# Two expert layers of a decoder: rows moved by token through an inverse permutation

**Profile.** The page is one execution under the profiler, slowest core; times in us unless marked ns, Lnnn a source line. Parts: engine busy times, 40 slices in busy tenths (PEclk is TensorE's granted clock), DMA queues, the critical chain, the costliest instruction groups (busy, mean ns, idle before and its releaser), DMA issues. The chain is left out here.

```text
span 1794.1 us, 24950 instructions
## 1 busy us (share of the span) xinstructions
PE 1200.6 (67%) x6390; PEld 722.7 (40%) x6413; DVE 1164.1 (65%) x2457; ACT 713.5 (40%) x1687; POOL 804.1 (45%) x710
## 2 busy tenths in 40 slices
PE   3688777788888578886079717999997286110770
PEld 1122222222223445665046505888884155110550
DVE  7779999999996636655123355666656966760232
ACT  2556555556554246651023214565653052000330
POOL 5049888889886246651500171333333601006006
PEclk9899999999999769995579958999976596555995
DMA  4000000000000100006111110000000203001213
GB/s 146 0 1 0 0 0 0 0 0 0 0 0 0 65 1 1 0 1 216 39 48 49 40 40 1 1 0 0 0 1 1 47 0 111 0 0 47 66 56 94
DMA packets 50206, 48.20 MB, mean 27 GB/s; under 512 B 5730, under 2 KB 46434, under 8 KB 48994
## 3 DMA queue, kind: packets, MB, share of 16 engines
q1 hardware_dynamic: 46050, 39.11, 7.0%
q0 software_dynamic: 4096, 8.40, 1.6%
HBM read 30.31 MB, written 17.17 MB: 26 GB/s over the span
## 5 line engine op out<-in xcount | busy, mean ns | idle before, releaser
L604 POOL TENSOR_TENSOR rec_hc<-rec_hst,rec_cb 128x1024 f32<-128x1024 f32 x128 | 301.7, 2357 | 57.1 <-DVE rec_hst L559 56.6
L559 DVE TENSOR_TENSOR_SCAN rec_hst<-ps,rec_u 128x1024 f32<-128x1024 f32 x128 | 291.6, 2278 | 0.3 <-POOL rec_u L595 0.3
L496 PE MATMUL ps<-rec_hc,wts 128*128 128x512 f32 x512 | 265.6, 643 | 14.6 <-DVE scan_xs L566 11.4
L515 ACT ACTIVATE ps<-scan_delta,scan_negA 128x504 f32 x256 | 164.9, 676 | 172.3 <-DVE rec_hst L559 172.3
L1165 PE MATMUL ps<-lstm_h,wts 128*128 (+1 forms) x1024 | 147.2, 292 | 11.1 <-DVE lstm_h L1353 10.6
L1165 PEld LDWEIGHTS ps<-lstm_h,wts 128*128 128x128 f32 x1024 | 138.2, 207 | 26.4 <-issue 14.0
L496 PEld LDWEIGHTS ps<-rec_hc,wts 128*128 128x128 f32 x512 | 93.2, 199 | 118.6 <-issue 79.4
L546 DVE TENSOR_TENSOR rec_u<-rec_dx,ps 128x768 f32<-128x768 f32 (+1 forms) x128 | 123.0, 961 | 2.2 <-DVE rec_dx L539 1.5
L197 POOL TENSOR_TENSOR n_rstd<-n_a,neghalf 128x8 f32<-128x8 f32 x24 | 40.7, 1694 | 169.9 <-DVE n_a L153 169.9
L231 PE MATMUL ps<-wts,n_xr 128*128 128x128 f32 x128 | 34.3, 434 | 117.5 <-DVE n_xr L175 87.7
L1112 POOL TENSOR_TENSOR rw_raw<-rw_kept,rw_xz 128x128 f32<-128x128 f32 (+1 forms) x80 | 32.1, 401 | 175.6 <-DVE rw_xz L1346 173.8
(11 more groups left out here) (337 smaller groups left out, 2879.7 us busy)
## 6 DMA issues: line engine op xcount, KB each, us to landing
places<-zero SPq DMA_DIRECT2D x20, 256.0 KB, 3.7
sw_w<-in_w SPq DMA_DIRECT2D x2, 2048.0 KB
se_xr<-places SPq DMA_DIRECT2D x43, 64.0 KB, 1.8
ee_xr<-places SPq DMA_DIRECT2D x43, 64.0 KB, 1.8
place_results<-se_y SPq DMA_DIRECT2D x40, 64.0 KB, 1.5
place_results<-ee_y SPq DMA_DIRECT2D x40, 64.0 KB, 1.6
wts<-in_packed SPq DMA_DIRECT2D x1, 2382.0 KB, 11.1
X<-in_x SPq DMA_DIRECT2D x4, 512.0 KB, 5.7
```

The costliest lines, as they stand in the source:

```text
L496: ins = pe.matmul(bank_y[h], g.ident, hc[:, n % LR, h * CH:(h + 1) * CH], start=(n == 0), stop=(n == NS - 1))
L515: ins = act.activation(later(dec[n % SR][:, h, :]), later(delta[:, h, bass.ts(c, CH)]), ACT.Exp, scale=negA[:, h * NS + n:h * NS + n + 1])
L559: ve.tensor_tensor_scan(hst[:, n % LR, :], dec[n % SR].rearrange("p h t -> p (h t)"), u[:, n % LR, :], 0.0, ALU.mult, ALU.add).then_inc(hr ...
L604: pool.tensor_tensor(three(hc[:, n % LR, :]), three(hst[:, n % LR, :]), over_h(cb[:, n % LR, :]), ALU.mult).then_inc(hcready, 1)
```

**Starting point.**

| what | value |
|---|---|
| time, median of 3 runs | 1798.39 us (1789.96 to 1799.45) |
| the profiled execution's own time | 1795.43 us |
| its span in the trace | 1794.1 us |
| busy PE, DVE, POOL, ACT | 67%, 65%, 45%, 40% |
| layer 0: dispatch, experts, n3 with the combination | about 862 to 907, 907 to 1024, 1024 to 1079 us |
| layer 1: dispatch, experts, combination and store | about 1614 to 1658, 1658 to 1748, 1748 to 1794 us |

**Task.**

```python
# layer 0: x = x + ffn0(layernorm(x)): relu, biases, capacity 640
probs = softmax(xn @ gate_w + gate_b);  expert = argmax(probs);  pos = rank of the token in its expert
y = where(pos < 640, relu(xn @ w1[expert] + b1[expert]) @ w2[expert] + b2[expert], 0)
x = x + max(probs) * y
# layer 1: x = x + ffn1(layernorm(x)): gelu, no biases
tok2exp = expert that chose the token (512 each), else argmax(probs)
x = x + probs[tok2exp] * (gelu(xn @ W1[tok2exp]) @ W2[tok2exp])
```

**Change tried.**

`dispatch` and its block are gone. The norm stage writes the normalised rows in token order to DRAM (`rows_dram`) by plain DMAs on ACT's queue. At the end of the router's block the inverse permutation, from slot to token, is made from one-hot products: VectorE compares each token's tile number (43 wide) and lane (128 wide) with constants, and 32 bf16 matmuls of 86 columns add up, for each slot, the token's row and tile. In `experts`, GpSimd gathers each tile's rows by token with an indirect DMA, and scatters each result tile by token with another; SP's loads and stores are gone. `Combine` then reads the results, which lie in token order, with eight plain loads of 256 KB. The result buffer is zeroed once, in an earlier stage (`clear_results`), where the sorted buffer was zeroed in both layers.

```diff
+# norm stage, ACT, after each group of 4 tiles
+                    if keep:
+                        act.dma_start(by_token(g.rows_dram, c), rows(c)).then_inc(keep, 16)
...
-def dispatch(nc, g, tag, r, slots, win, loads):
...
-                for n in range(NT):
-                    pool.indirect_dma_start(g.buf, bass.IndirectOffsetOnAxis(ap=slots[:, n:n + 1], axis=0), g.rows[:, n, :], None).then_inc(scattered, 16)
-                pool.wait_ge(scattered, 16 * NT)
...
+def clear_results(sp, g):
+    for c in range(NC):
+        sp.dma_start(by_token(g.results_dram, c), g.zero[:].rearrange("p (a d) -> p a d", d=D)).then_inc(g.cleared, 16)
...
+class Inverse:
...
+    def spread(self, ve, ch, slot):
...
+        ch.link(ve.tensor_copy(self.slot_i[:], slot))
+        ch.inc(ve.tensor_scalar(self.tile_i[:], self.slot_i[:], 7, None, ALU.arith_shift_right))
+        ch.link(ve.tensor_scalar(self.lane_i[:], self.slot_i[:], P - 1, None, ALU.bitwise_and))
+        ch.inc(ve.tensor_copy(self.tile[:], self.tile_i[:]))
+        ch.link(ve.tensor_copy(self.lane[:], self.lane_i[:]))
+        ve.tensor_tensor(self.in_tile[:], row(g.w("tileidx"), NT), over(self.tile[:], PAD_TILES), ALU.is_equal).then_inc(self.tiled, 1)
+        ve.wait_ge(self.tiled, 1)
+        ve.tensor_scalar(self.named[:, :, 0, :], self.in_tile[:], g.w("pcol"), None, ALU.mult).then_inc(self.named_rows, 1)
+        for k in range(4):
+            h = slice(k * NT // 4, (k + 1) * NT // 4)
+            ve.tensor_tensor(self.in_lane[:, h, :], row(g.w("lanes"), NT // 4), over(self.lane[:, h], P), ALU.is_equal).then_inc(self.laned, 1)
+    def name_tiles(self, pool):
...
+        pool.tensor_tensor(self.named[:, :, 1, :], self.in_tile[:], col, ALU.mult).then_inc(self.named_rows, 1)
+    def find(self, pe):
...
+            ins = pe.matmul(self.bank, self.in_lane[:, n, :], self.named[:, n, :, :].rearrange("p a k -> p (a k)"),
+                            start=(n == 0), stop=(n == NT - 1))
+    def index(self, ve, ch):
...
+        ch.link(ve.scalar_tensor_tensor(self.token[:], self.bank[:, PAD_TILES:], float(P), self.low[:], ALU.mult, ALU.add))
...
+        ch.inc(ve.tensor_copy(self.idx[:], self.token[:]))
+        ch.link(ve.tensor_scalar(self.idx_from[:], self.token[:], float(T), None, ALU.min))
...
 def experts(...):
-            @block.sync
...
-                    sp.dma_start(xr[:, r, :], g.buf[bass.ts(k, P), :]).then_inc(row_in[r], 16)
...
-                    sp.dma_start(g.out[bass.ts(k, P), :], y[:, r, :]).then_inc(out_done[r], 16)
...
+            @block.gpsimd
+                LATE = 4
+                pool.sem_inc(y_free, RING)
+                def gather(k):
+                    pool.indirect_dma_start(xr[:, k % RING, :], None, g.rows_dram,
+                                            bass.IndirectOffsetOnAxis(ap=inverse.idx_from[:, k:k + 1], axis=0)).then_inc(row_in[k % RING], 16)
+                def scatter(k):
+                    pool.indirect_dma_start(g.results_dram, bass.IndirectOffsetOnAxis(ap=inverse.idx[:, k:k + 1], axis=0),
+                                            y[:, k % RING, :], None).then_inc(out_done[k % RING], 16)
+                pool.wait_ge(spilled, 16 * NC)
+                for k in range(RING):
+                    gather(k)
+                for k in range(TILES):
+                    if k + RING < PAD_TILES:
+                        pool.wait_ge(turned, k + 1)
+                        gather(k + RING)
+                    if k >= LATE:
+                        pool.wait_ge(out_done[(k - LATE) % RING], 16 * ((k - LATE) // RING + 1))
+                        pool.sem_inc(y_free, 1)
+                    pool.wait_ge(yready, k + 3)
+                    scatter(k)
...
 class Combine:
...
+    def fetch(self, sp):
+        for c in range(NC):
+            sp.dma_start(self.g.rows[:, c * TPC:(c + 1) * TPC, :], by_token(self.g.results_dram, c)).then_inc(self.got[c], 16)
...
-            pool.indirect_dma_start(self.row[:, n % self.G, :], None, self.g.out,
-                                    bass.IndirectOffsetOnAxis(ap=self.places[:, n:n + 1], axis=0)).then_inc(self.got[n % self.G], 16)
...
+            if n % TPC == 0:
+                ve.wait_ge(self.got[n // TPC], 16)
```

More of the change, by code:

```diff
@@ L104, in sem_maker, with by_token, norm_stage @@
     return make
-def norm_stage(nc, g, tag, rms=False, gain=None, keep=False, place=None, fetch=None, prior=None, follow=None):
+def by_token(dram, c):
+    return dram[0:T, :].rearrange("(a p) d -> p a d", p=P)[:, c * TPC:(c + 1) * TPC, :]
+def norm_stage(nc, g, tag, rms=False, gain=None, keep=None, place=None, fetch=None, prior=None, follow=None):
     with ExitStack() as ctx:
@@ L128, in norm_stage @@
         with nc.Block() as block:
-            if fetch is not None:
+            if fetch is not None or prior is not None:
                 @block.sync
                 def _(sp):
-                    fetch(sp)
+                    if prior is not None:
+                        prior.fetch(sp)
+                    if fetch is not None:
+                        fetch(sp)
             @block.vector
@@ L208, in add_residual @@
                         pool.tensor_tensor(g.X[:, tiles, :], g.X[:, tiles, :], xc[:, c % R], ALU.add).then_inc(kept, 1)
[L210 to L214, removed]
                 steps = (root, root_of_square, add_residual) if rms else (root,)
                 for k in range(PARTS + len(steps) - 1):
-                    gather(k + 1)
                     for lag, step in enumerate(steps):
@@ L683, in fetch @@
         sp.dma_start(g.ctxT[:], g.ctxT_dram).then_inc(g.ctxT_in, 16)
+        clear_results(sp, g)
         sp.wait_ge(g.ctxT_in, 16)
@@ L1551, in __init__ @@
         self.slot = self.sb("slot", [P, NT])
-        self.slot_u = self.sb("slot_u", [P, NT], U32)
         self.weight = self.sb("weight", [P, NT])
@@ L1653, in experts, with __init__ @@
-def experts(nc, g, tag, F, w1, w2, owner, func, b1=None, b2=None):
+def clear_results(sp, g):
+    for c in range(NC):
+        sp.dma_start(by_token(g.results_dram, c), g.zero[:].rearrange("p (a d) -> p a d", d=D)).then_inc(g.cleared, 16)
+    sp.dma_start(g.rows_dram[T:T + P, :], g.zero[:, 0:D]).then_inc(g.cleared, 16)
+    sp.wait_ge(g.cleared, 16 * (NC + 1))
+class Inverse:
+    def __init__(self, r):
+        sb, sem = r.sb, r.sem
+        self.g = r.g
+        self.slot_i, self.lane_i, self.tile_i = (sb(n, [P, NT], I32) for n in ("slot_i", "lane_i", "tile_i"))
+        self.lane, self.tile = sb("lane", [P, NT]), sb("tile", [P, NT])
+        self.in_tile = sb("in_tile", [P, NT, PAD_TILES], BF16)
+        self.named = sb("named", [P, NT, 2, PAD_TILES], BF16)
+        self.in_lane = sb("in_lane", [P, NT, P], BF16)
+        self.low, self.token = sb("low", [P, PAD_TILES]), sb("token", [P, PAD_TILES])
+        self.idx, self.idx_from = sb("idx", [P, PAD_TILES], U32), sb("idx_from", [P, PAD_TILES], U32)
+        self.tiled, self.named_rows, self.laned, self.found = sem("tiled"), sem("named_rows"), sem("laned"), sem("found")
+        self.bank = self.g.bank[2][:, 0:2 * PAD_TILES]
+    def spread(self, ve, ch, slot):
+        g = self.g
+        over = lambda a, w: a.rearrange("p (n o) -> p n o", o=1).broadcast_to([P, a.shape[1], w])
+        row = lambda a, n: a.rearrange("p (o w) -> p o w", o=1).broadcast_to([P, n, a.shape[1]])
+        ch.link(ve.tensor_copy(self.slot_i[:], slot))
[10 more added lines that the diff above has]
+    def name_tiles(self, pool):
+        pool.wait_ge(self.tiled, 1)
+        col = self.g.w("ncol").rearrange("p (n o) -> p n o", o=1).broadcast_to([P, NT, PAD_TILES])
+        pool.tensor_tensor(self.named[:, :, 1, :], self.in_tile[:], col, ALU.mult).then_inc(self.named_rows, 1)
+    def find(self, pe):
+        pe.wait_ge(self.named_rows, 2)
+        for n in range(NT):
+            if n % (NT // 4) == 0:
+                pe.wait_ge(self.laned, n // (NT // 4) + 1)
+            ins = pe.matmul(self.bank, self.in_lane[:, n, :], self.named[:, n, :, :].rearrange("p a k -> p (a k)"),
+                            start=(n == 0), stop=(n == NT - 1))
+        ins.then_inc(self.found, 1)
+    def index(self, ve, ch):
+        ve.wait_ge(self.found, 1)
+        ch.link(ve.tensor_copy(self.low[:], self.bank[:, 0:PAD_TILES]))
+        ch.link(ve.scalar_tensor_tensor(self.token[:], self.bank[:, PAD_TILES:], float(P), self.low[:], ALU.mult, ALU.add))
+        ch.link(ve.scalar_tensor_tensor(self.low[:], self.token[:], 0.0, self.g.w("trash"), ALU.is_equal, ALU.mult))
+        ch.link(ve.scalar_tensor_tensor(self.token[:], self.token[:], -1.0, self.low[:], ALU.add, ALU.add))
+        ch.inc(ve.tensor_copy(self.idx[:], self.token[:]))
+        ch.link(ve.tensor_scalar(self.idx_from[:], self.token[:], float(T), None, ALU.min))
@@ L1656, in experts @@
+def experts(nc, g, tag, F, w1, w2, owner, func, inverse, spilled, win, loads, b1=None, b2=None):
     FB = F // P
@@ L1664, in experts @@
         y = sb("y", [P, RING, D])
```

(99 more changed lines are left out.)

**After the run.** The kernel now needs 4.4% less time.

The kernel takes 1719.17 us (median of 4 runs, 1708.65 to 1721.51) against 1798.16 us: a ratio of 0.956, with an interval of 0.951 to 0.961. The profiled execution's span went from 1794.1 to 1715.8 us, 78.3 us less.

| stage | before | after | difference | forecast |
|---|---|---|---|---|
| layer 0, slots known to experts | 46.3 | 12.4 | -33.9 | -33 |
| layer 0, experts | 116.4 | 127.2 | +10.8 | +5 |
| n3 with the combination | 57.0 | 34.6 | -22.4 | -18 |
| layer 1, slots known to experts | 47.2 | 12.8 | -34.4 | -33 |
| layer 1, experts | 89.0 | 115.3 | +26.3 | +24 |

A forecast was written before the change was run, and what follows sets the result against it. Around the expert layers the kernel was taken as bound by GpSimd's indirect DMAs, not arithmetic. Terms of -66 -18 -24 +24 +5 summed to -79 us, so 1719 us, with 1695 to 1745 in eight cases of ten.

The forecast's parts named there:

- The dispatches: Both layers: the dispatches of 45 and 44 us go, the inverse on VectorE stands in their place; -66 us for both.
- The inverse: In place of each dispatch: about 8 us of wide VectorE operations, with small steps and last matmuls 12 us per layer.
- n3: Gathers held 43.5 us; VectorE, busy 13.69 of 23 us there, would need about 26 us by itself: -18 us.
- the last stage: About 11 us of additions, a first load and last store of some 6 us each: about 22 us, -24 us.
- Layer 1's experts: 83 transfers on GpSimd, about 104 us, with semaphore steps, last landing and drain about 114, against about 90: +24 us.
- Layer 0's experts: They took 117 us, with TensorE at about the same pace as GpSimd: +5 us.
- What was put at nothing: The rows' plain stores and the earlier clearing were said to lie under other work.
- The way to end slower: VectorE's work stretches GpSimd's transfers from 1.25 to about 2.3 us; 166 add 170 us, about 1890 us; chance of slower 0.03.

**Why the prediction was right.**

**The main cause of the measured outcome.** 128 indirect transfers stood in stages in which they were the limit, one every 1.25 to 1.27 us, and every 1.40 in n3 (the norm stage that combines layer 0's results), where GpSimd has other work between them: two dispatch blocks with no other engine at work, and two combinations in which VectorE added rows as they came. The change takes them out of these stages. From the finished slots to the experts it takes 12.4 and 12.8 us (the inverse permutation) instead of 46.3 and 47.2, n3 34.6 instead of 57.0 us, the last stage, layer 1's combination, 18.1 instead of 46.6: 119.2 us won in all. It makes 166 transfers in the experts instead, which grow by 10.8 and 26.3 us. With the gather by token alone the kernel took 1734.0 us (ratio 0.963), with the scatter by token alone, and the inverse paid on top of dispatch, 1777.2 (0.985); whole, 1719.2 (0.956).

**The dispatches, forecast -66 us.** They gave -68.3. From the finished slots the parts that went took 46.3 and 47.2 us, where the forecast counted the dispatch blocks alone, 45 and 44. The inverse was put at 12 us, 8 of them by a VectorE operation of 1024 columns; it took 12.4 and 12.8. The wide operations took 9.1 us, 1.1 more than forecast, and the small steps and last matmuls less than the 4 us set for them.

**n3 and the last stage, forecast -18 and -24 us.** They gave -22.4 and -28.5. Both were sized too small by some 4 us, and the trace tells why. For n3 the forecast took VectorE's 13.69 us of work in 23 us as the rate of the whole 43.5 us of gathers, 26 us in all. In the 21 us before, it had only 7.73:

```profile
1024.00:1045.00 21.00, 0.00 (x0) 0.00 (x0) 7.73 (x30) 0.00 (x0) 16.14 (x17) 0.54 0.18 50
```

So it had 21.4 us of work beside the gathers, and 43.5 less 21.4 would have given -22. For the last stage the forecast added about 11 us of additions, a first load of 6 and a last store of 6. But the 11 us were additions made one at a time as rows came (32 of 0.357 us), which take 8.6 us when they follow one another, and loads, additions and stores overlap: eight loads of 256 KB and four stores of 512 KB fill the stage of 18.1 us at 232 GB/s.

**Layer 1's experts, forecast +24 us, bound by GpSimd.** They gave +26.3, and the mechanism is shown. With gather and scatter both on GpSimd it starts a transfer every 1.28 us without a break, so that a tile takes 2.56 us. With the gather or the scatter alone it has idle time between transfers, and the stage takes 91.7 us (gathers) or 93.3 (scatters) against 89.0 before and 115.3 with both.

**Layer 0's experts, forecast +5 us.** They gave +10.8, twice the forecast; this is the term that was mis-sized. The pace was right, TensorE's and not GpSimd's, which waits 23.9 us for results: up to the last result the stage takes 117.4 us instead of 114.5, and 1.7 of the 2.9 us are a later first result. What was missed stands at the end: from the last result to the next stage it takes 9.8 us instead of 1.9. 6.84 us of that are GpSimd's drain, for which a forecast of +5 in all left no room. It grows with the transfers made in the block: 2.67 us for 32 (the dispatch before), 3.31 for 40 (the scatter alone), 6.84 for 83, each time 82 to 83 ns per transfer. Layer 1 pays it as well; there the 10 us that the forecast had set beside the 104 us of transfers, for semaphore steps, landing and drain together, covered it.

**What was put at nothing**, the rows' plain stores and the earlier clearing, cost little: the kernel reaches layer 0's slots 0.6 us later, and takes 1.0 us more in the stages ahead of layer 1's slots in which the rows are stored.

**The way to end slower**, VectorE's work stretching GpSimd's transfers from 1.25 to 2.3 us, did not come. Beside VectorE's 41 and 28 us of work in the experts they take 0.942 us busy as gathers alone (median), 0.953 as scatters alone (0.958 in the dispatch, where VectorE stood still), 0.968 and 0.987 as gathers and scatters in turn; no median there is 5% above that of the same transfer alone. No row showed 2.3 us; the longest was 1.51 us busy. The Trainium skill, GPSIMD Engine Reference, section Key points, says that GpSimd shares its SBUF interfaces with VectorE and contends with VectorE instructions in a 2-port mode or with two SBUF inputs. The trace can agree only in n3 of the kernel before, where two transfers took 1.51 us, each beside three additions in a row whose tiles lie in SBUF; those additions also free the buffers that the transfers wait for, so the cause stays open. The experts' VectorE operations read their first operand from PSUM; whether that is why no more is seen there was not tried.

**What offset what.** The errors were +5.8 and +2.3 us in the experts, -4.4 and -4.5 in the combinations, -2.3 in the dispatches, and 3.8 us in stages outside the sum. They cancel, and that the total came out at 1719 in both is luck: the terms are right to 2 to 6 us.

**What to carry to other kernels.**

GpSimd has a price per indirect transfer (1.25 to 1.28 us here), and where little else works beside it that price is the stage's time; moved beside work it is nearly free as long as the engine's own sum stays below the stage: 43 transfers added 2.7 us to a stage of 89 us, 83 added 26.3. So count the transfers of a stage against its time before you move more there: in layer 1 the scatter by token, added to the gather, costs 23.6 us in the experts to win 29.2 in the last stage, and in layer 0 8.2 to win 21.2. And let an engine that makes many of them be done well before its block ends: the drain of 83 stood at the end and cost 6.84 us in each layer, that of the 43 gathers alone ended over 12 us before the block did and cost nothing.

**What the runs showed of the hardware that was not expected.**

GpSimd's drain at the end of a block takes 82 to 83 ns for each indirect transfer made in it, though all of them have landed: 2.668 us (32), 3.313 us (40), 6.842 us (83); with no transfer in the block it took 0.040 us (the experts before). Where GpSimd does not wait for the landing first, the drain is recorded from before the last transfers on and is longer, 5.6 and 6.1 us behind 43 gathers and 10.9 us behind 32 in the last stage of the kernel before, and gives no price. Why was not tried.

The pace of indirect transfers is set by GpSimd's own time for each, 0.94 to 0.99 us busy and 0.30 us between, and not by the landing, 2.3 us (scatters) and 2.5 and 3.1 us (gathers) after issue in the medians of the kernel after, which overlap. The Trainium skill, DMA: Bandwidth & Descriptors, section Anatomy of one DMA — SWDGE (gpsimd) path, gives about 2.0 us fixed and bytes / 436e9 for a transfer that GpSimd issues, an estimate of 2.15 us for 64 KB. The scatters' 2.3 us are near it; the gathers take longer. The same section of the Trainium skill calls descriptor generation "small, variable". Here the measurement differs, if GpSimd's busy time is that generation: 0.94 to 0.99 us for 128 rows, and with the 0.30 us between it bounds a stage.
